# A decoder kernel's latent attention: the same instructions in another order

## The chip, the cores and the metric

The kernel runs on the 8 cores of one Trainium2 chip. Its time is the device time in microseconds of the slowest core.

## The reference

The reference is a decoder of two layers on x of shape (4, 256, 256), each layer with an attention, a cross attention to a context of shape (4, 256, 64) and a feed-forward part, all behind layer norms and added to x. The change is in the second layer's cross attention, a latent attention of 16 heads:

```python
q_hk = (hidden_q @ Wq.T).reshape(b, s, H, K)
q_big = jnp.einsum('bshk,hkq->bshq', q_hk, w_kc_q)
kv_rope = kv_c * cos[None] + _rotate_half(kv_c) * sin[None]
q_r = jnp.einsum('bshq,hqr->bhsr', q_big, W_qr)
k_r = jnp.einsum('bld,hdr->bhlr', kv_rope, W_kr)
scores = jnp.einsum('bhsr,bhlr->bhsl', q_r, k_r)
attn = jax.nn.softmax(scores, axis=-1)
ctx_c = jnp.einsum('bhsl,bld->bhsd', attn, kv_rope)
ctx_lat = jnp.einsum('bhsd,hkd->bshk', ctx_c, w_kc_kv)
out = ctx_lat.reshape(b, s, H * K) @ Wo.T
```

What follows is `x + out`, a layer norm and a mixture of 16 routed and 2 shared experts.

## The kernel before

Two cores share a batch element; each owns 128 of its 256 tokens. Weights are laid out for each core ahead and loaded by DMA into SBUF. All matmuls are float32. The weight products of the latent attention are folded: a query of 64 numbers per head and token comes from one product (`qe0`, `qe1`), and the output product takes a folded weight `W2` (`fw0` to `fw3`), so the attention stage itself is only scores, softmax, context and output.

Work is written out by hand in one order for each engine. On TensorE each piece of work has a name, and the names take the eight PSUM banks in turn (class `Banks`): a name waits until the earlier holder of its bank is copied out. Semaphores `filled` and `evacuated`, one of each per bank, carry the order between engines.

The 16 heads go in 8 pairs j. In the stage of the diff the pieces are:
- `sc` j: the scores of a pair, 128 x 512 in one bank (line 739; two pairs are issued together). It needs the queries `qe`.
- maximum of a pair on VectorE (line 1384), then two exponentials on ScalarE with the row sums (line 1027), which also free the bank.
- scaling of a pair on VectorE: a reciprocal (line 1391) and two multiplications (line 1395), in place in the buffers `PX`, of which there are six for eight pairs.
- `px` j: four transposes of a pair on TensorE (line 749), and their copy on ScalarE into `PXT` (line 1039).
- `cx` 0 and 1: the context of four pairs, on TensorE in two halves marked + and - (line 760), each half behind the copies of two pairs; copied by VectorE into `CT` (line 1408).
- `ex` 0: the output product, 8 pairs in one accumulation, in halves + and - of four pairs (line 769). The half + needs the copied `cx` 0, the half - the copied `cx` 1. VectorE adds the result to X (line 1409).

Before, one list `E_STEPS` sets the order on TensorE and on ScalarE (which acts on its `sc` and `px` entries), and `E_DVE` that on VectorE. SyncE's loads and GpSimd have no part in the stage. Behind it come layer norm 8 and the experts, whose weights have been loaded by then.

Of the kernel before, what the change touches and what calls it, by code (L numbers as in the profile page):

```python
# [18 lines left out]
ACT = mybir.ActivationFunctionType  # L19
AX = mybir.AxisListType  # L20

P = 128
# [45 lines left out]
def decoder_kernel(nc, t, out):  # L68
    NT = 2
    D = t["x"].shape[2]  # L70
# [4 lines left out]
    PAIRS = H // 2  # L75
# [22 lines left out]
    order += D_ORDER  # L98
    order += ["ft3", "ht71", "fw3", "qe0", "qe1"]

    E_STEPS = ["sc0", "sc1", "sc2", "sc3", "sc4", "sc5", "px0", "px1", "sc6", "sc7", "px2", "px3", "cx0+", "px4", "px5", "px6", "cx0-",
               "px7", "cx1+", "cx1-", "ex0+", "ex0-"]

    E_DVE = ["sc0", "sc1", "sc2", "sc3", "px0", "px1", "sc4", "sc5", "px2", "px3", "sc6", "sc7", "px4", "px5", "px6", "px7", "cx0-",
             "cx1-"]
    order += [name.strip("+") for name in E_STEPS if not name.endswith("-")]
    F_PAIRS = NE // 2
    F_ORDER = ["ht81", "lg", "gu0", "gu1"]
# [3 lines left out]
    banks = Banks(order)  # L112

    with ExitStack() as ctx:
# [13 lines left out]
        ident, causal, ones = const[:, 0:P], const[:, P:2 * P], const[:, 2 * P:3 * P]  # L128
# [40 lines left out]
        def carve(*shape, rows=P):  # L169
            n = int(np.prod(shape))  # L170
            v = arena[0:rows, at_col[0]:at_col[0] + n]
            at_col[0] += n
            assert at_col[0] <= ARENA, at_col
            if len(shape) == 1:
                return v
            names = "abcde"[:len(shape)]
            return v.rearrange(f"p ({' '.join(names)}) -> p {' '.join(names)}", **dict(zip(names, shape)))
# [53 lines left out]

        at_col[0] = 0
        QE = carve(PAIRS, P)
        PX_BUFS = 6
        PX = carve(PX_BUFS, 2, D)
        PXT = carve(PAIRS, 2, C, P)
        CT = carve(PAIRS, P)
        nmx = carve(H)
# [13 lines left out]
        filled = [sem(f"filled{b}") for b in range(8)]  # L252
# [14 lines left out]
        tile = lambda n: slice(n * P, (n + 1) * P)  # L267
# [69 lines left out]
        def _(pe):  # L337
# [139 lines left out]
            for name, w in (("aq", WQA), ("ak", WKA)):  # L477
                pb = fill(name)
                full(chunks(pb[:, 0:D], lambda c: w[:, c, :], lambda c: HT[:, c, :]), name)
            pb = fill("av")  # L480
            for n in range(NT):
                last = chunks(pb[:, n * DA:(n + 1) * DA], lambda c: HT[:, c, tile(n)], lambda c: WVA[:, c, :])
            full(last, "av")
            pe.wait_ge(loaded["kv"], 16)
            pb = fill("kv")
            pe.matmul(pb[0:DC, 0:D], wkT, ctxT, start=True, stop=True)
            for n in range(C):
                last = pe.matmul(pb[:, D + n * DC:D + (n + 1) * DC], ctxT[:, tile(n)], wkT, start=True, stop=True)
# [3 lines left out]
            pb = fill("at")  # L492
# [9 lines left out]
            pb = fill("wsum")  # L502
            full(pe.matmul(pb[:, 0:1], ones, col[:, 0:1], start=True, stop=True), "wsum")
            pe.wait_ge(loaded["gb"], 32)
            pb = fill("gb")
# [212 lines left out]
            for j in two:  # L718
                if j:
                    evac("ft3")  # L720
                pb = fill(f"qe{j}")
                for i in range(4):
                    last = chunks(pb[:, tile(i)], lambda c: Tall[:, c, tile(4 * j + i)], lambda c: HT[:, c, own_tokens])
# [3 lines left out]
            def context_step(kind, j, part):  # L727
                name = f"{kind}{j}"
                if kind == "sc":

                    if j % 2:
                        return
                    if j % 4 == 0:
                        evac(f"qe{j // 4}")
                    pair_banks, lasts = [fill(name), fill(f"sc{j + 1}")], [None, None]
                    for k in range(2):
                        for x in range(2):
                            rows = slice(x * DC, (x + 1) * DC)
                            lasts[x] = pe.matmul(pair_banks[x][:, k * D:(k + 1) * D], QE[rows, j + k, :], krT[rows, :],
                                                 start=True, stop=True)  # L740
                    for x in range(2):
                        full(lasts[x], f"sc{j + x}")
                    return
                elif kind == "px":
                    pe.wait_ge(s["px_scaled"], j + 1)
                    pb = fill(name)
                    for k in range(2):
                        for c in range(C):
                            last = pe.transpose(pb[:, tile(2 * k + c)], PX[:, j % PX_BUFS, k, c * P:(c + 1) * P], ident)  # L749
                elif kind == "cx":  # L750

                    pb = fill(name) if part == "+" else ps[:, banks.bank(name), :]
                    at = 4 * j + 2 * "+-".index(part)
                    for u in (at, at + 1):
                        evac(f"px{u}")
                    for i in (0, 1) if part == "+" else (2, 3):
                        for c in range(C):
                            for x in range(2):
                                u, k = 4 * j + 2 * (i // 2) + x, i % 2
                                last = pe.matmul(pb[x * DC:(x + 1) * DC, tile(i)], kr[:, c, :], PXT[:, u, k, c, :],  # L760
                                                 start=(c == 0), stop=(c == C - 1))
                else:
                    at = 4 * "+-".index(part)
                    pb = fill(name) if part == "+" else ps[:, banks.bank(name), :]
                    evac(f"cx{at // 4}")
                    if part == "-":
                        evac("fw3")
                    for p in range(at, at + 4):
                        last = pe.matmul(pb[:, 0:D], CT[:, p, :], W2[:, p, :], start=(p == 0), stop=(p == PAIRS - 1))  # L769
                if part != "+":  # L770
                    full(last, name)
# [8 lines left out]
            pb = fill("lg")  # L780
# [27 lines left out]
            for p in range(F_PAIRS):  # L808
                if p + 2 < F_PAIRS:
                    experts_in(p + 2)  # L810
                if p == 0:
                    pe.wait_ge(s["comb_ready"], 1)
                    pb = fill("cb")
# [5 lines left out]
        def _(act):  # L819
            own = Steps(act, act_steps)  # L820

            def full(name):
                act.wait_ge(filled[banks.bank(name)], banks.after(name))
                return ps[:, banks.bank(name), :]

            def evac(ins, name):
                own.mark(ins, evacuated[banks.bank(name)], banks.after(name))
# [36 lines left out]
            for n in two:  # L864
                act.wait_ge(s["amin_ready"], n + 1)
                a = amin[:, n * D:(n + 1) * D]
                own.mark(act.activation(a, a, ACT.Exp), s["aexp_ready"], n + 1)
            pb = full("av")
            own.step(act.mul(VV[:, 0, 0:DA], pb[:, 0:DA], prefix_on))
            evac(act.copy(VV[:, 1, 0:DA], pb[:, DA:2 * DA]), "av")  # L870
            pb = full("kv")
# [147 lines left out]
            def exps(j):  # L1019
                pb = full(f"sc{j}")  # L1020
                act.wait_ge(s["emax_ready"], j + 1)
                if j >= PX_BUFS:
                    before = f"px{j - PX_BUFS}"
                    act.wait_ge(filled[banks.bank(before)], banks.after(before))
                for k in range(2):
                    h = head_of(j, k)
                    ins = act.activation(PX[:, j % PX_BUFS, k, :], pb[:, k * D:(k + 1) * D], ACT.Exp, bias=nmx[:, h:h + 1],  # L1027
                                         accum_out=esum[:, h:h + 1])
                    if k:
                        evac(ins, f"sc{j}")  # L1030
                    else:
                        own.step(ins)

            for name in E_STEPS:
                kind, j = name[:2], int(name[2])
                if kind == "sc":
                    exps(j)
                elif kind == "px":
                    evac(act.copy(PXT[:, j].rearrange("p h c t -> p (h c t)"), full(name)), name)
            inverse_root((OWN,), eps_ln)  # L1040


# [2 lines left out]
            for p in range(F_PAIRS):  # L1045
                pb = full(f"gu{p}")
# [25 lines left out]
        def _(dve):  # L1072
            own = Steps(dve, dve_steps)

            def full(name):
                dve.wait_ge(filled[banks.bank(name)], banks.after(name))
                return ps[:, banks.bank(name), :]

            def evac(ins, name):
                own.mark(ins, evacuated[banks.bank(name)], banks.after(name))  # L1080
# [306 lines left out]
            def scale(j):  # L1387
                h0 = head_of(j, 0)
                total = esum[:, h0:h0 + 3:2]
                dve.wait_ge(evacuated[banks.bank(f"sc{j}")], banks.after(f"sc{j}"))  # L1390
                own.step(dve.reciprocal(total, total))
                own.settle()
                for k in range(2):
                    px = PX[:, j % PX_BUFS, k, :]
                    ins = dve.tensor_scalar(px, px, esum[:, head_of(j, k):head_of(j, k) + 1], None, ALU.mult)  # L1395
                    if k:
                        own.mark(ins, s["px_scaled"], j + 1)
                    else:
                        own.step(ins)

            for name in E_DVE:
                kind, j = name[:2], int(name[2])
                if kind == "sc":
                    maxima(j)
                elif kind == "px":
                    scale(j)
                elif kind == "cx" and name.endswith("-"):
                    evac(dve.tensor_copy(CT[:, 4 * j:4 * j + 4, :].rearrange("p a b -> p (a b)"), full(name[:3])), name[:3])
            evac(dve.tensor_tensor(X[:, OWN, :], full("ex0")[:, 0:D], X[:, OWN, :], ALU.add), "ex0")
            own.settle()  # L1410

# [167 lines left out]
```

## Time and profile before

| | |
|---|---|
| time, median of 3 runs | 179.03 us (178.62 to 179.17) |
| the profiled execution: time, span of its slowest core | 178.87 us, 177.0 us |
| spans of the 8 cores | 174.1 to 177.0 us |
| TensorE busy | 163.1 us (92% of the span) |
| VectorE busy | 99.1 us (56%) |
| ScalarE busy | 61.9 us (35%) |
| share of the chain that ended last: TensorE, VectorE, ScalarE | 80%, 13%, 3% |

The profile is of one execution, on the slowest core unless another is named. Busy shares are averages over stages with different limits. In the rows, PE is TensorE's matmuls, PEld its weight loads, DVE VectorE and ACT ScalarE. A line is of the kernel before. Times in the rows count from the start of the span.

### The profile page before, as it was taken

Reading aid. Unit: us, or ns where it says so; the run is one execution under the profiler, and the core shown is the slowest. Engines: PE = TensorE matmul, PEld = TensorE weight load, DVE = VectorE, ACT = ScalarE, POOL = GpSimd, SP = SyncE. Lnnn points to the kernel's source line nnn. Section 1 sums busy time; section 2 is a strip of 40 time slices with the busy share of each in tenths; the row PEclk is TensorE's granted clock in tenths of the full one; section 3 lists DMA queues with packets and bytes.
Section 4 is the critical chain, followed back from the end, with each engine's and each line's share of the span. In section 5 each row is a group of like instructions: output and inputs, shape, how many; then the busy total and the mean of one; then the engine's idle time right before and its main releaser. Section 6 shows DMA issues by size and latency. Waiting matters only on the chain.

```text
span 177.0 us, 3162 instructions; the slowest of 8 cores (174.1 to 177.0 us)
## 1 busy us (share of the span) xinstructions
PE 163.1 (92%) x1229; PEld 128.4 (73%) x1229; DVE 99.1 (56%) x279; ACT 61.9 (35%) x159; POOL 5.1 (3%) x14
## 2 busy tenths in 40 slices
PE   7899999898799999999999978979968997999993
PEld 7886787594698554795556666867935896999991
DVE  1547669886742427949250357340499335865654
ACT  2132334424332270314625326121299501522120
POOL 0000000003600000000000000000000000000000
PEclk9999999999999999999999999996999999999999
DMA  7899999999999980498000079900000000000000
GB/s 167 199 242 278 373 237 333 356 311 260 335 274 293 382 283 10 133 331 244 6 0 4 0 247 323 304 20 0 0 0 0 4 0 4 0 0 0 4 0 31
DMA packets 5243, 26.50 MB, mean 150 GB/s; under 512 B 984, under 2 KB 1581, under 8 KB 3373
## 3 DMA queue, kind: packets, MB, share of 16 engines
q1 hardware_dynamic: 5229, 26.30, 49.1%
q8 instruction: 10, 0.16, 0.4%
q14 instruction: 4, 0.03, 0.1%
HBM read 26.17 MB, written 0.13 MB: 149 GB/s over the span
## 4 chain that ended last, share of the span: by engine, by line
PE 80%; DVE 13%; ACT 3%; issue 2%; ACTq 0%; POOL 0%; DVEq 0%; POOLq 0%
PE ps L356 28%; PE ps L365 7%; PE ps L690 4%; PE ps L419 3%; PE ps L797 3%; PE ps L424 3%; DVE arena L1384 3%; DVE arena L1395 2%; PE ps L634 2%; PE ps L661 2%; PE ps L393 2%; PE ps L769 2%; PE ps L570 2%; PE ps L610 2%; PE ps L760 2%
## 5 line engine op out<-in xcount | busy, mean ns | idle before, releaser
L356 PEld LDWEIGHTS ps<-HT,dw 128*128 128x128 f32 x208 | 24.6, 192 | 0.8 <-issue 0.5
L356 PE MATMUL ps<-HT,dw 128*128 128x128 f32 x208 | 25.0, 276 | 0.0
L356 PE MATMUL ps<-dw,HT 128*128 128x512 f32 x48 | 22.6, 603 | 0.5 <-ACT HT L854 0.5
L365 PE MATMUL ps<-warm 128*128 128x128 f32 x96 | 16.0, 324 | 1.0 <-POOL warm L1055 1.0
L365 PEld LDWEIGHTS ps<-warm 128*128 128x128 f32 x96 | 14.6, 233 | 2.0 <-POOL warm L1055 1.0
L356 PEld LDWEIGHTS ps<-dw,HT 128*128 128x128 f32 x48 | 8.4, 190 | 8.4 <-issue 7.3
L836 ACT ACTIVATE nt<-mv,const 128x1 f32<-128x1 f32 (+1 forms) x11 | 3.2, 295 | 20.4 <-DVE mv L1093 20.3
L1303 DVE TENSOR_TENSOR arena<-ps,const 128x512 f32<-128x512 f32 x8 | 5.2, 686 | 9.2 <-PE ps L647 5.4
L1048 ACT ACTIVATE arena<-ps,fb 128x128 f32<-128x128 f32 x18 | 5.5, 365 | 13.4 <-PE ps L356 13.3
L1456 DVE SCALAR_TENSOR_TENSOR arena<-ps,fb,arena 128x128 f32<-128x128 f32 x18 | 5.4, 346 | 6.0 <-ACT arena L1048 6.0
L1027 ACT ACTIVATE arena<-ps,arena 128x256 f32<-128x256 f32 x16 | 7.4, 491 | 3.1 <-DVE arena L1384 3.0
L1472 DVE SCALAR_TENSOR_TENSOR X<-ps,CB,X 128x256 f32<-128x256 f32 x16 | 7.7, 484 | 1.1
L690 PE MATMUL ps<-dw,arena 128*128 128x256 f32 x32 | 7.3, 381 | 0.9 <-ACT arena L997 0.9
L797 PE MATMUL ps<-dw,arena 128*128 128x256 f32 x32 | 8.1, 380 | 0.0
L419 PEld LDWEIGHTS ps<-FB,arena 128*128 128x128 f32 x64 | 7.5, 192 | 0.6 <-issue 0.5
L419 PE MATMUL ps<-FB,arena 128*128 128x64 f32 x64 | 7.8, 275 | 0.0
L690 PEld LDWEIGHTS ps<-dw,arena 128*128 128x128 f32 x32 | 5.9, 190 | 1.8 <-issue 1.1
L749 PE MATMUL ps<-const,arena 128*128 128x128 f32 x32 | 5.2, 286 | 2.0 <-DVE arena L1395 1.8
L1310 DVE RECIPROCAL arena<-ps 128x512 f32<-128x512 f32 x2 | 6.6, 3327 | 0.6 <-PE ps L590 0.6
L1344 DVE TENSOR_REDUCE arena<-arena 128x4 f32<-128x512 f32 x4 | 2.6, 681 | 7.4 <-ACT arena L987 7.4
L1128 DVE COPY HT<-ps 128x256 f32<-128x256 f32 x5 | 2.1, 425 | 7.8 <-PE ps L375 7.8
L1088 DVE BATCH_NORM_STATS2 st<-X 128x6 f32<-128x256 f32 x10 | 4.2, 424 | 4.1 <-DMA X<-in_x 3.8
(222 smaller groups left out, 279.0 us busy)
## 6 DMA issues: line engine op xcount, KB each, us to landing
arena<-in_fold_out SPq DMA_DIRECT2D x4, 1152.0 KB, 11.6
dw<-in_ffn_in SPq DMA_DIRECT2D x3, 1024.0 KB, 8.6
arena<-in_fold_q SPq DMA_DIRECT2D x2, 1152.0 KB, 11.9
dw<-in_ffn_out SPq DMA_DIRECT2D x1, 2304.0 KB, 14.4
dw<-in_wv SPq DMA_DIRECT2D x4, 512.0 KB, 8.9
dw<-in_wg SPq DMA_DIRECT2D x4, 512.0 KB, 6.2
dw<-in_wo SPq DMA_DIRECT2D x1, 2048.0 KB, 12.7
dw<-in_ffn_in SPq DMA_DIRECT2D x1, 1536.0 KB, 6.7
```

What stands on the lines that cost most here:

```text
L356: last = pe.matmul(dst, lhsT(c), rhs(c), start=(c == 0), stop=(c == C - 1))
L365: pe.matmul(ps[:, banks.bank(name), 0:P], warm[:], warm[:], start=True, stop=True)
L419: last = pe.matmul(pb[:, c * HG * DC + j * DC:c * HG * DC + (j + 1) * DC], FOLD3[:, h, c * P:(c + 1) * P], FB[:, h % 2, h % 8 // 2, :], st ...
L424: last = pe.matmul(pb[(j % 2) * DC:(j % 2 + 1) * DC, (j // 2) * D:(j // 2 + 1) * D], FOLD3[:, h, D:D + DC], FOLD3[:, h, D + DC:], start=Tr ...
L690: last = pe.matmul(ps[:, banks.bank("dx"), 0:D], OT[:, h, :], WO[:, h, :], start=(h == 0), stop=(h == H - 1))
L797: last = pe.matmul(pb[:, e * D:(e + 1) * D], YC[:, 2 * p + e, :], FO[:, 2 * p + e, :], start=True, stop=True)
L1027: ins = act.activation(PX[:, j % PX_BUFS, k, :], pb[:, k * D:(k + 1) * D], ACT.Exp, bias=nmx[:, h:h + 1], accum_out=esum[:, h:h + 1])
L1048: own.mark(act.activation(Y[:, 2 * p + e, :], pb[:, tile(2 * e)], ACT.Gelu, bias=fb[:, 0, 2 * p + e:2 * p + e + 1]), s["y_ready"], 2 * p + ...
L1310: evac(dve.reciprocal(RC[:, quarter(j)], full(f"cu{j}")), f"cu{j}")
L1384: own.mark(dve.tensor_reduce(nmx[:, h0:h0 + 3:2], full(f"sc{j}").rearrange("p (k l) -> p k l", k=2), AX.X, ALU.max, negate=True), s["emax_ ...
L1456: ins = dve.scalar_tensor_tensor(out=YC[:, n, :], in0=pb[:, tile(2 * e + 1)], scalar=fb[:, 1, n:n + 1], in1=Y[:, n, :], op0=ALU.add, op1=A ...
L1472: ins = dve.scalar_tensor_tensor(out=x, in0=pb[:, e * D:(e + 1) * D], scalar=CB[:, 2 * p + e:2 * p + e + 1], in1=x, op0=ALU.mult, op1=ALU.add)
```

## The change

Three lists now stand where two stood: `E_STEPS` is TensorE's alone, `E_DVE` names maxima and scalings, and `E_ACT` exponentials and copies. The buffers `PX` become eight, and a wait of the exponentials goes with that. No instruction is added or taken away on TensorE, VectorE or ScalarE.

```diff
-    E_STEPS = ["sc0", "sc1", "sc2", "sc3", "sc4", "sc5", "px0", "px1", "sc6", "sc7", "px2", "px3", "cx0+", "px4", "px5", "px6", "cx0-",
-               "px7", "cx1+", "cx1-", "ex0+", "ex0-"]
-
-    E_DVE = ["sc0", "sc1", "sc2", "sc3", "px0", "px1", "sc4", "sc5", "px2", "px3", "sc6", "sc7", "px4", "px5", "px6", "px7", "cx0-",
-             "cx1-"]
+    E_STEPS = ["sc0", "sc1", "sc2", "sc3", "sc4", "sc5", "sc6", "sc7", "px0", "px1", "px2", "cx0+", "px3", "px4", "cx0-", "px5",
+               "px6", "cx1+", "px7", "ex0+", "cx1-", "ex0-"]
+
+    E_DVE = ["max0", "max1", "max2", "scale0", "max3", "scale1", "max4", "scale2", "max5", "scale3", "max6", "scale4", "max7",
+             "scale5", "scale6", "scale7", "cx0", "cx1"]
+    E_ACT = ["exp0", "exp1", "exp2", "exp3", "copy0", "exp4", "copy1", "exp5", "copy2", "exp6", "copy3", "exp7", "copy4",
+             "copy5", "copy6", "copy7"]
...
-        PX_BUFS = 6
-        PX = carve(PX_BUFS, 2, D)
+        PX = carve(PAIRS, 2, D)
...
-                if j >= PX_BUFS:
-                    before = f"px{j - PX_BUFS}"
-                    act.wait_ge(filled[banks.bank(before)], banks.after(before))
...
-            for name in E_STEPS:
-                kind, j = name[:2], int(name[2])
-                if kind == "sc":
+            for name in E_ACT:
+                j = int(name[-1])
+                if name.startswith("exp"):
                     exps(j)
-                elif kind == "px":
-                    evac(act.copy(PXT[:, j].rearrange("p h c t -> p (h c t)"), full(name)), name)
+                else:
+                    evac(act.copy(PXT[:, j].rearrange("p h c t -> p (h c t)"), full(f"px{j}")), f"px{j}")
```

## Rows read from the trace of the kernel before

**Rows 1.** The page: busy time, share of the span and instructions of each engine.

```profile
PE 163.1 (92%) x1229; PEld 128.4 (73%) x1229; DVE 99.1 (56%) x279; ACT 61.9 (35%) x159; POOL 5.1 (3%) x14
```

**Rows 2.** Spans and mean granted clock of two cores.

```profile
core 1: 175.5 us, clock 1.000
...
core 3: 177.0 us, clock 0.990
```

**Rows 3.** The chain of waits in the stage: start, length, engine and line.

```profile
127.18 2.48 DVE arena L1384 x4
...
136.52 0.63 DVE arena L1395 x2
...
137.19 0.66 PE ps L749 x4
...
141.35 3.67 PE ps L769 x16
...
145.04 0.44 DVE X L1409
```

**Rows 4.** Timeline of VectorE: start, length, instruction, and idle time before it.

```profile
129.59 0.15 DVE L1391 RECIPROCAL arena<-arena 128x2 f32<-128x2 f32 x1
...
136.32 0.16 DVE L1391 RECIPROCAL arena<-arena 128x2 f32<-128x2 f32 x1
...
137.05 0.16 DVE L1391 RECIPROCAL arena<-arena 128x2 f32<-128x2 f32 x1
137.24 0.62 DVE L1395 TENSOR_SCALAR arena<-arena 128x256 f32<-128x256 f32 x2
...
141.40 0.69 DVE L1408 COPY arena<-ps 128x512 f32<-128x512 f32 x1 [1.79 <-PE ps L760]
```

**Rows 5.** Timeline of ScalarE in the stage.

```profile
127.97 0.47 ACT L1027 ACTIVATE arena<-ps,arena 128x256 f32<-128x256 f32 x1 [3.04 <-DVE arena L1384]
...
131.13 0.51 ACT L1027 ACTIVATE arena<-ps,arena 128x256 f32<-128x256 f32 x1
131.49 0.24 ACT L1027 ACTIVATION_READ_ACCUMULATOR arena<-ps,arena 128x1 f32 x1
131.81 0.47 ACT L1027 ACTIVATE arena<-ps,arena 128x256 f32<-128x256 f32 x1
...
133.62 1.09 ACT L1039 COPY arena<-ps 128x512 f32<-128x512 f32 x2
134.57 0.52 ACT L1027 ACTIVATE arena<-ps,arena 128x256 f32<-128x256 f32 x1
...
139.49 0.59 ACT L1039 COPY arena<-ps 128x512 f32<-128x512 f32 x1 [0.52 <-PE ps L749]
```

**Rows 6.** Timeline of TensorE's matmuls (PE) and weight loads (PEld).

```profile
130.45 1.38 PE L749 MATMUL ps<-const,arena 128*128 128x128 f32 x8 [1.57 <-DVE arena L1395]
...
134.82 0.88 PEld L760 LDWEIGHTS ps<-arena,kr 128*64 128x64 f32 x16 [0.59 <-issue]
...
137.77 0.85 PEld L760 LDWEIGHTS ps<-arena,kr 128*64 128x64 f32 x16 [0.17 <-issue]
...
138.80 0.42 PEld L749 LDWEIGHTS ps<-const,arena 128*128 128x128 f32 x4 [0.17 <-issue]
...
139.38 1.73 PEld L760 LDWEIGHTS ps<-arena,kr 128*64 128x64 f32 x32 [0.17 <-issue]
...
141.28 3.32 PEld L769 LDWEIGHTS ps<-W,arena 128*128 128x128 f32 x16 [0.17 <-issue]
```

**Rows 7.** Busy time of each engine and granted clock (PEclk), in two stretches.

```profile
120.00:121.00 1.00, 1.00 (x8) 0.47 (x4) 0.16 (x1) 0.00 (x0) 0.00 (x0) 0.50 0.00 0
...
129.00:130.00 1.00, 0.00 (x0) 0.00 (x0) 0.96 (x4) 1.00 (x5) 0.00 (x0) 1.00 0.00 0
```

**Rows 8.** Timeline of TensorE ahead of the stage: core 3, then core 1.

```profile
119.63 1.98 PE L424 MATMUL ps<-arena 128*64 128x256 f32 x8
...
119.67 1.08 PE L424 MATMUL ps<-arena 128*64 128x256 f32 x8
```

More of the change, by code:

```diff
@@ L748, in context_step @@
                         for c in range(C):
-                            last = pe.transpose(pb[:, tile(2 * k + c)], PX[:, j % PX_BUFS, k, c * P:(c + 1) * P], ident)
+                            last = pe.transpose(pb[:, tile(2 * k + c)], PX[:, j, k, c * P:(c + 1) * P], ident)
                 elif kind == "cx":
@@ L1021, in exps @@
                 act.wait_ge(s["emax_ready"], j + 1)
-                if j >= PX_BUFS:
-                    before = f"px{j - PX_BUFS}"
-                    act.wait_ge(filled[banks.bank(before)], banks.after(before))
                 for k in range(2):
                     h = head_of(j, k)
-                    ins = act.activation(PX[:, j % PX_BUFS, k, :], pb[:, k * D:(k + 1) * D], ACT.Exp, bias=nmx[:, h:h + 1],
+                    ins = act.activation(PX[:, j, k, :], pb[:, k * D:(k + 1) * D], ACT.Exp, bias=nmx[:, h:h + 1],
                                          accum_out=esum[:, h:h + 1])
@@ L1393, in scale @@
                 for k in range(2):
-                    px = PX[:, j % PX_BUFS, k, :]
+                    px = PX[:, j, k, :]
                     ins = dve.tensor_scalar(px, px, esum[:, head_of(j, k):head_of(j, k) + 1], None, ALU.mult)
@@ L1401, in _ @@
             for name in E_DVE:
-                kind, j = name[:2], int(name[2])
-                if kind == "sc":
+                j = int(name[-1])
+                if name.startswith("max"):
                     maxima(j)
-                elif kind == "px":
+                elif name.startswith("scale"):
                     scale(j)
-                elif kind == "cx" and name.endswith("-"):
-                    evac(dve.tensor_copy(CT[:, 4 * j:4 * j + 4, :].rearrange("p a b -> p (a b)"), full(name[:3])), name[:3])
+                else:
+                    evac(dve.tensor_copy(CT[:, 4 * j:4 * j + 4, :].rearrange("p a b -> p (a b)"), full(name)), name)
             evac(dve.tensor_tensor(X[:, OWN, :], full("ex0")[:, 0:D], X[:, OWN, :], ALU.add), "ex0")
```

## The prediction

> **What bounds the kernel now.** I read the page's busy shares first [rows 1]: TensorE is busy 92% of the span, but that is an average, and the diff touches one stage only. Core 3 is the slowest core, with a span of 177.0 us [rows 2], and all times below are from it. The profiled execution took 178.87 us, 1.87 us more than its span; the median of the runs is 179.03, 0.16 above it. I sum in us on the span and lay the difference on 179.03.
>
> Next the chain of waits through the latent attention stage [rows 3]. It starts with the first maximum at 127.18 and ends with the addition to X at 145.04, 17.86 us. The reader is to see that it changes engine once: up to 137.15 it is all VectorE (maxima, reciprocals, scalings, back to back), then all TensorE to the end. So two things count: when TensorE gets to its last stretch of work, and whether this stretch stays without a hole.
>
> The timelines by engine give the rates. VectorE [rows 4]: four maxima take from 127.18 to 129.59, 0.60 us each; one pair's scaling takes 137.05 - 136.32 = 0.73; the last one ends at 137.86, 0.81 after its reciprocal began. ScalarE [rows 5]: eight exponentials start between 127.97 and 131.13, so 0.45 each and 0.90 for a pair, whose sum is read out 0.60 after its second began; two copies of transposed probabilities take the 0.95 from 133.62 to the next exponential, 0.475 each, and the second ends at 134.71, some 0.60 after its start. TensorE, by its weight loads [rows 6]: half of a context product (16 instructions) 138.80 - 137.77 = 1.03; the four transposes of a pair 0.58; both halves of the second context product 141.28 - 139.38 = 1.90; the output product and what follows to the addition 145.04 - 141.28 = 3.76, of which the 16 matmuls are 3.67 [rows 3], so 1.84 for half of it. Handovers: from a ScalarE copy's end to TensorE 0.11 (134.71 to 134.82), from the start of a pair's transposes to their copy 0.69 (138.80 to 139.49), from VectorE's scaling to TensorE 0.04 (137.15 to 137.19 [rows 3]), from the next start on TensorE to the VectorE copy of a finished context product 0.12 (141.28 to 141.40).
>
> **The change, part by part.** The instructions are the same in number and shape; so no engine's total changes, only holes can come or go.
>
> *Six probability buffers become eight.* This removes a wait of ScalarE's exponentials of pairs 6 and 7 for the transposes of pairs 0 and 1. In the trace the first of those exponentials starts right behind a copy, at 134.57, and nothing is idle before it [rows 5]: the wait was covered by that copy and costs nothing to lose. ScalarE's one hole, from about 131.57 to 131.81, is ahead of pair 4 and was for a maximum; in the new order that maximum comes sooner against its exponential. ScalarE was off the chain in either case.
>
> *Scores first on TensorE.* The pairs 6 and 7 now come straight behind the first six, in a time in which TensorE idled anyway: 1.57 us before the first transposes [rows 6]. Taking them out of the later stretch is a gain only if TensorE is the late one there; up to 134.82 it is not, as its weight loads idle 0.59 ahead of the first context product [rows 6]. I put both at nothing. The banks move with the order, and each new holder waits for one that is free long before: scores 6 and 7 for the two query banks, copied out before the first maximum.
>
> *Maxima and scalings in turn on VectorE.* The same 8 x 0.60 and 8 x 0.73. Scaling j needs the exponentials of pair j. Walked through in the new order, scalings 0 to 6 find theirs ready (scaling 0 with nothing to spare: 127.18 + 3 x 0.60 = 128.98 against 128.99 for the first sum, if that comes as it did before). Scaling 7 would start at 127.18 + 8 x 0.60 + 7 x 0.73 = 137.09. ScalarE's last exponential is later, below. Where VectorE waits there, 0.2 us, nothing hangs on it, as TensorE is behind.
>
> *Copies between exponentials on ScalarE.* ScalarE runs without a hole from 127.97. Copy 3 starts after seven pairs of exponentials and three copies: 127.97 + 7 x 0.90 + 3 x 0.475 = 135.70, and ends at 136.31; the last sum is read at 136.18 + 0.45 + 0.61 = 137.24. Each maximum is there 0.3 us or more before its exponential (the last: 127.18 + 8 x 0.60 + 5 x 0.73 = 135.63 against 136.18). Now the second half of the first context product, which needs it, stands on TensorE ahead of the transposes of pairs 5, 6 and 7.
>
> *TensorE's own order, and the output product in two halves.* From there, with the rates above:
> - second half of context 0: 136.31 + 0.11 = 136.42, to 137.45
> - transposes 5 and 6: to 138.03 and 138.61 (pair 4's are done by 135.9: copy 1 ends at 133.55, the first half of context 0 runs from 133.66 to 134.69, transposes 3 and 4 behind it)
> - first half of context 1 waits for copy 5: 137.45 + 0.69 + 0.59 + 0.11 = 138.84, to 139.87; a hole of 0.23
> - transposes 7: to 140.45 (their input was ready at 138.1)
> - first half of the output product: 142.29 (its input, the copied context 0, is there at 138.8, behind scaling 7)
> - second half of context 1: 143.32 (copy 7 is done at 141.15)
> - VectorE's copy of context 1: 143.44 to 144.13
> - second half of the output product from 144.17: to 146.01, the addition at 146.10.
>
> Against 145.04 that is +1.06 us. The reason can be told without the sum. In both orders TensorE has done transposes 7 and the first half of context 1 at about 140.4. Then the same three pieces are left. Before, the first half of the output product stood between the second half of context 1 and the second half of the output product, and its 1.84 us covered VectorE's copy. Now it stands ahead of both, so the handover 0.12 + 0.69 + 0.04 = 0.85 is bare. The cover bought in exchange is for the copy of transposes 7, which cost nothing before either, as the first half of context 1 (0.95) stood behind those transposes. The rest, 0.2, is the extra changes between kinds of work.
>
> Bounds, with copies between exponentials as the step that the trace doesn't show. If the three copies cost ScalarE nothing, copy 3 still waits for transposes 3: copy 1 would end at 133.1, the first context half at 134.2, transposes 3 be handed over at 134.9 and copy 3 end at 135.5, 0.8 earlier: +0.25. If each costs its lone 0.59 [rows 5] instead of 0.475, it ends 0.35 later: +1.4. Half a context product at 0.95 (1.90 / 2) instead of 1.03 at the two places behind the hole takes 0.16 off. I take 0.475, as it was measured with an exponential right behind the copy. Everything after the addition (layer norm, experts) is the same code behind the same hand-over, at the same pace. No DMA is moved.
>
> **The rivals.**
>
> *TensorE keeps up and the last scaling sets the end (faster).* If TensorE were free when scaling 7 is done, at 138.1, the new order would be good: 138.1 + 0.58 + 1.84 + 1.03 + 0.85 + 1.84 + 0.09 = 144.33, 0.7 earlier than before, 178.3 us. For this the work queued from the second half of context 0 on (1.03 + 1.16 + 1.03, and the hole) would have to start at 134.7, copy 3 to end at 134.6 instead of 136.31. The price turns from loss to gain where copy 3 ends at about 135.25. Against it: even copies that cost ScalarE nothing bring it to 135.5 only, so TensorE's own pieces would have to be shorter too. For it: the trace shows no copy between two single pairs, and no transposes right behind a context half other than the one at 138.80. 0.07.
>
> *The hole is hidden after all (no change).* TensorE's pieces overlap more in the new order than their starts in rows 6 say, and copies between exponentials come near to costing nothing: +0.25, 179.3 us. 0.13.
>
> *The clock falls.* TensorE would work in bursts in the first part, 0.58 us of transposes each 1.33 us (a maximum and a scaling), up to 133.6. In the trace the granted clock is 1.00 (2.4 GHz) there, although TensorE idled a whole microsecond of it [rows 7]. But ahead of the stage, on core 3, it was 0.50 (1.2 GHz) at 120 [rows 7]: the same 8 matmuls took 1.98 us where core 1 took 1.08 [rows 8], and core 3's span is longer than core 1's by 1.5 us [rows 2]. The same fall inside the stage or behind the new hole would give 179.03 + 1.1 + 1.5 = 181.6 us. 0.12.
>
> The Trainium skill ("TensorE: Matmul & The Clock Gate", section "A second HAM failure mode: psum-queue depth-cycling") says that short idles between groups of matmuls can make the clock swing between its two levels and cost throughput. By that rule this would be the likely case and the time 181.6; by the rows here, where the stage already idles so and keeps 1.00, the sum stays at +1.1.
>
> *The fall of core 3 goes elsewhere.* The time is that of the slowest core, and core 3 leads by that 1.5 us. Were the fall absent in most runs after, the loss would be more than paid: 179.03 - 1.5 + 1.1 = 178.6. The code up to there is unchanged, and the three runs lie within 0.55 us, so I take it to be there in some core each time. 0.05.
>
> **The numbers.** The forecast as summed holds 0.63 of the chance, 180.1 us, its own range 179.5 to 180.6. A measurement of this kernel can tell 0.3%, 0.54 us, from no change. Faster: the 0.07 of the first rival, and half of the last's 0.05, which lies 0.4 below: 0.10. Same: the no-change 0.13 and the other half of the last: 0.16. Slower: 0.63 of the forecast, whose lower edge would just be told from no change, and 0.12 of the clock, less 0.01 for that edge: 0.74. The range reaches down to 178.7, into the no-change case and part of the faster one, and up to 181.4, most of the way to the clock case.
>
> **What the changed profile would show.** Right: the stretch from the first maximum to the addition 18.9 us instead of 17.86; VectorE without holes up to scaling 6; copy 3 ending some 8.3 us after the first exponential, and TensorE's second half of context 0 right behind it; a hole of some 0.8 us on TensorE, released by VectorE's copy of the context, ahead of its last eight output matmuls. Wrong: copy 3 done over 1 us earlier than that; transposes 7 starting within 0.2 us of scaling 7; the output product's 16 matmuls without a hole; or a granted clock under 1.00 between the first maximum and the experts.

## The result and the profile after

The changed kernel took 181.61 us (median of 4 runs, 180.42 to 203.24) against 179.10 us (178.62 to 179.93) for the kernel before beside it: a ratio of 1.014, interval 1.0073 to 1.0206. On a later chip it took 181.32 against 178.83, 1.0117 (1.0070 to 1.0164). It is slower, by 1.2% to 1.4%, and by more than the 1.06 us of the sum. The first median lies 0.2 us above the range of the prediction. In one run of the changed kernel (203.24) and in most runs of experiments e5 to e8 some cores ran some 20 us longer at a lower clock throughout: the medians count such runs, the ratios of the experiments leave out these and all others over 1.5% above the fastest of their kernel (the rest are called comparable), and of such profiles only the undisturbed cores are read. The first ratio is that of the two medians, 181.61 / 179.10. The three runs beside the 203.24 are 180.42, 180.84 and 182.38, on average 181.21 against 179.19, so +2.0 us, with their middle one inside the range. How far above +1.06 the change lies is told better by the later chip: 180.79 against 178.58 over the comparable runs, +2.2.

First the view of spans and clocks of the changed kernel. Before, core 3 alone was under 1.00 [rows 2].

```profile
core 0: 175.4 us, clock 1.000
core 1: 176.9 us, clock 0.990
...
core 3: 176.9 us, clock 0.988
core 4: 178.6 us, clock 0.977
core 5: 178.0 us, clock 0.978
core 6: 176.8 us, clock 0.987
core 7: 176.6 us, clock 0.998
```

The stage (start of the first maximum to start of the addition to X) in both profiles, from the timelines of VectorE, by core:

| core | 0 | 1 | 2 | 3 | 4 | 5 | 6 | 7 |
|---|---|---|---|---|---|---|---|---|
| before | 17.86 | 17.86 | 17.86 | 17.86 | 17.86 | 17.86 | 17.86 | 17.85 |
| changed | 19.07 | 19.90 | 19.88 | 19.89 | 20.05 | 20.05 | 20.05 | 19.08 |

So there are two prices. Cores 0 and 7 pay 1.21 us, the six others 2.02 to 2.19. From the addition to the end all cores take 32.0 to 32.2 us in both kernels.

**At full clock** (granted clock 1.00 through the whole stage). The timelines of core 0, changed: TensorE, then ScalarE (its first exponential and copy 3), then VectorE (first maxima, scaling 7, copy of context 1, addition).

```profile
130.90 1.09 PE L761 MATMUL ps<-arena,kr 128*64 128x128 f32 x16 [0.56 <-ACT arena L1037]
...
133.70 1.09 PE L761 MATMUL ps<-arena,kr 128*64 128x128 f32 x16 [0.69 <-ACT arena L1037]
134.73 1.09 PE L750 MATMUL ps<-const,arena 128*128 128x128 f32 x8
136.15 1.09 PE L761 MATMUL ps<-arena,kr 128*64 128x128 f32 x16 [0.33 <-ACT arena L1037]
137.18 0.66 PE L750 MATMUL ps<-const,arena 128*128 128x128 f32 x4
137.67 1.89 PE L770 MATMUL ps<-W,arena 128*128 128x256 f32 x8
139.49 1.09 PE L761 MATMUL ps<-arena,kr 128*64 128x128 f32 x16
141.38 1.99 PE L770 MATMUL ps<-W,arena 128*128 128x256 f32 x8 [0.79 <-DVE arena L1406]
```

```profile
125.12 0.47 ACT L1025 ACTIVATE arena<-ps,arena 128x256 f32<-128x256 f32 x1 [3.04 <-DVE arena L1382]
...
132.86 0.70 ACT L1037 COPY arena<-ps 128x512 f32<-128x512 f32 x1
```

```profile
124.34 1.89 DVE L1382 TENSOR_REDUCE arena<-ps 128x2 f32<-128x512 f32 x3 [0.36 <-PE ps L740]
...
134.52 0.17 DVE L1389 RECIPROCAL arena<-arena 128x2 f32<-128x2 f32 x1 [0.19 <-ACT arena L1025]
...
140.63 0.69 DVE L1406 COPY arena<-ps 128x512 f32<-128x512 f32 x1 [4.70 <-PE ps L761]
143.41 0.42 DVE L1407 TENSOR_TENSOR X<-ps,X 128x256 f32<-128x256 f32 x1 [2.09 <-PE ps L770]
```

Read from the first maximum at 124.34: copy 3 starts 7.74 after the first exponential (forecast 7.73), the second half of context 0 at +9.36 (forecast 9.24), and scaling 7 at +10.18 behind a wait of 0.19 (forecast 0.2). As forecast, TensorE stands idle for 0.79 ahead of the last half of the output product, for VectorE's copy of context 1. Before, this copy ran beside the output product and nobody waited for it [rows 3, 4].

**With a lower clock.** Core 4 is the slowest. Its chain of waits in the second part of the stage:

```profile
132.51 0.49 ACT arena L1037
...
133.13 1.97 PE ps L761 x16
135.10 1.06 PE ps L750 x4
...
136.19 0.59 ACT arena L1037
...
136.91 1.09 PE ps L761 x16
...
143.85 0.70 DVE arena L1406
...
144.59 2.01 PE ps L770 x8
```

The 16 matmuls of the first half of context 0 take 1.97 us where those of core 0 took 1.09. Transposes 3 come late with it, copy 3 starts at +9.62 instead of +8.52 from the first maximum, and the second half of context 0 at +10.34 instead of +9.36: 0.98 late, just what the stage ends late. Busy time and granted clock (the third number from the end) say why. First core 4:

```profile
130.00:132.00 2.00, 0.73 (x5) 0.49 (x6) 1.96 (x7) 2.00 (x10) 0.00 (x0) 1.00 0.00 0
132.00:134.00 2.00, 1.45 (x12) 1.24 (x14) 1.93 (x7) 2.00 (x9) 0.00 (x0) 0.73 0.00 0
134.00:136.00 2.00, 2.00 (x17) 1.67 (x14) 1.93 (x8) 1.30 (x5) 0.00 (x0) 0.50 0.00 0
```

and core 0, with the same work:

```profile
128.00:130.00 2.00, 0.96 (x7) 0.73 (x8) 1.97 (x7) 2.00 (x8) 0.00 (x0) 1.00 0.00 0
130.00:132.00 2.00, 1.45 (x21) 1.06 (x19) 1.93 (x8) 2.00 (x9) 0.00 (x0) 1.00 0.00 0
132.00:134.00 2.00, 1.31 (x14) 1.11 (x16) 1.93 (x9) 2.00 (x9) 0.00 (x0) 1.00 0.00 0
```

Transposes 0 to 2 of core 4 are one group of 0.66 us each 1.33 us:

```profile
129.28 0.66 PE L750 MATMUL ps<-const,arena 128*128 128x128 f32 x4 [0.15 <-DVE arena L1393]
130.61 0.66 PE L750 MATMUL ps<-const,arena 128*128 128x128 f32 x4 [0.66 <-DVE arena L1393]
131.93 0.66 PE L750 MATMUL ps<-const,arena 128*128 128x128 f32 x4 [0.67 <-DVE arena L1393]
```

Behind the third of them, 5.7 to 6.8 us after the first maximum, the granted clock fell to 0.50 (1.2 GHz) on six cores, while it stayed 1.00 (2.4 GHz) on two. The Trainium skill ("TensorE: Matmul & The Clock Gate", section "A second HAM failure mode: psum-queue depth-cycling") says that frequent short idles between groups of matmuls make the clock go back and forth between its two levels; the fall agrees with this trace, where it came behind idle times of 0.66 us, but each of the six cores fell only once in the stage.

Cores 4 and 5 had fallen once more, ahead of the stage at 118 to 123 us, as core 3 had before [rows 7]; they alone have both and are the slowest. One such fall takes the mean clock of a core from 1.00 to about 0.990. Over all comparable runs on the later chip a core was under 0.9925 in 59 of 192 core runs of the kernel before and in 30 of 48 of the changed one. There the slowest core's span is 178.98 us on average against 176.77: +2.21. The order is 1.21 of it, and the rest, 1.0, is laid on the clock.

### The profile page after: what moved, and what is told of

Its sections match the earlier page's. It is cut to its first block, busy times and chain, and to the rows that moved or that the text cites. A ratio compares the mean times of both kernels' runs of the same rounds, so it can differ in the third digit from the quotient of the medians.

```text
span 178.6 us, 3162 instructions; the slowest of 8 cores (175.4 to 178.6 us)
## 1 busy us (share of the span) xinstructions
PE 164.1 (92%) x1229; PEld 129.7 (73%) x1229; DVE 98.7 (55%) x279; ACT 61.9 (35%) x159; POOL 5.0 (3%) x14
## 4 chain that ended last, share of the span: by engine, by line
PE 81%; DVE 8%; ACT 6%; issue 3%; ACTq 0%; POOL 0%; DVEq 0%; POOLq 0%
PE ps L357 28%; PE ps L366 7%; PE ps L691 4%; PE ps L420 3%; PE ps L761 3%; PE ps L798 3%; PE ps L425 3%; ACT arena L1025 2%; PE ps L635 2%; PE ps L662 2%; PE ps L394 2%; PE ps L770 2%; PE ps L571 2%; PE ps L611 2%; PE ps L376 1%
```

## The experiments

All times are medians with the ratio to the kernel before on the same chip: 178.89 us for e1 to e4, 178.83 for e9 to e12. A "fall" is one of the granted clock to 0.50. "Falls in the stage" are counted on the profiles, one execution each, over undisturbed cores; the last column counts mean clocks under 0.9925 wherever the fall was, over all comparable runs. "Ahead of the stage" below means behind layer norm 7, at 118 to 124 us. Some profiles show a core with one more fall, at about 18 us, in code that no edit here touches (three cores of e3, one each of e4, e9, e10, e11 and e12), and many show one in the last 2 us of the span, behind the last matmul, where it costs nothing.

| | time, ratio (interval) | stage at full clock | stage with a fall | falls in the stage | core runs under 0.9925 |
|---|---|---|---|---|---|
| before | | 17.86 | | 0 of 8 | 75 of 248, 59 of 192 |
| e1 old tail | 179.23, 1.0031 (0.9994 to 1.0068) | 17.56 to 17.60 | 18.55, 18.56, 19.65 | 3 of 8 | 54 of 80 |
| e2 warm gaps | 180.25, 1.0067 (1.0028 to 1.0105) | 19.12 to 19.17 | | 0 of 8 | 24 of 80 |
| e3 scores first | 179.38, 1.0005 (0.9965 to 1.0046) | 17.86 | 18.12 to 18.38 | 6 of 8 | 30 of 64 |
| e4 warm norm 7 | 177.72, 0.9955 (0.9930 to 0.9981) | 17.86 | | 0 of 8 | 12 of 88 |
| e5 tail and warm | | 17.63 to 17.65 | | 0 of 6 |  |
| e6 tail only | | 18.72 | | 0 of 6 |  |
| e7 changed again | | 19.07 | 19.90 to 20.07 | 4 of 6 |  |
| e8 changed, warm norm 7 | | 19.08 | 19.90 to 20.05 | 3 of 6 |  |
| e9 turns only | 179.25, 1.0026 (0.9992 to 1.0059) | 17.89 to 17.91 | | 0 of 8 | 35 of 88 |
| e10 as e5 | 177.53, 0.9937 (0.9909 to 0.9966) | 17.65 | | 0 of 8 | 7 of 96 |
| e11 changed | 181.32, 1.0117 (1.0070 to 1.0164) | 19.07 | 19.85 to 20.06 | 3 of 8 | 30 of 48 |
| e12 as e4 | 177.53, 0.9935 (0.9911 to 0.9959) | 17.85 | 18.04 | 1 of 8 | 14 of 96 |

**e1: the changed kernel with the old end of TensorE's list.**

```diff
-               "px6", "cx1+", "px7", "ex0+", "cx1-", "ex0-"]
+               "px6", "px7", "cx1+", "cx1-", "ex0+", "ex0-"]
```

> The changed kernel with one edit: TensorE's list ends as before (transposes 7, both halves of context 1, then both halves of the output product). Theory (order): the bare copy of context 1, 0.85 us, and the changes between kinds of work are what the changed order costs at full clock; the stage from the first maximum to the addition then takes 18.0 us on cores whose granted clock stays 1.00, instead of 19.07. Theory (clock): this edit leaves the burst pattern of transposes 0 to 2 alone, so the clock still falls in most cores in the stage and adds 0.8 to 1.0 us to theirs; total about 180.5 us. Rival (the hole itself lets the clock fall): no core falls in the stage, total about 179.2 us.

At full clock the stage is 17.57 us on core 0: 1.5 under the changed one, and 0.29 under before, where 18.0 was expected. The total of 180.5 was missed with it: it came out at 179.2. TensorE on core 0:

```profile
136.24 1.09 PE L761 MATMUL ps<-arena,kr 128*64 128x128 f32 x16 [0.68 <-ACT arena L1037]
137.26 1.53 PE L750 MATMUL ps<-const,arena 128*128 128x128 f32 x12
138.72 2.04 PE L761 MATMUL ps<-arena,kr 128*64 128x128 f32 x32
140.69 3.72 PE L770 MATMUL ps<-W,arena 128*128 128x256 f32 x16
```

The three pairs of transposes stand together, 1.46 us for the three and not 3 x 0.58, nothing waits for a copy between them, and all 16 output matmuls are one piece. So the new first part is by itself worth a little; it was the tail that lost. Falls in the stage stayed in three cores and cost 0.98 in two of them (in the third the clock stayed low twice as long, and it cost 2.1), 54 of 80 core runs were under 0.9925, and the total gained nothing over before. Order and clock are two prices.

**e6: the kernel before with only the new end of the list.**

```diff
-               "px7", "cx1+", "cx1-", "ex0+", "ex0-"]
+               "cx1+", "px7", "ex0+", "cx1-", "ex0-"]
```

> The kernel before with only the end of TensorE's list changed: first half of context 1, transposes 7, first half of the output product, second half of context 1, second half of the output product. Theory (order): context 1's copy stands bare, 0.85 us, and a little for the changes between kinds of work: the stage takes 18.7 to 18.85 us at full clock instead of 17.86, on every core, with no fall in the stage; total about 179.8 us. Rival (the copy is hidden unless the early part is turned too): 17.9 us.

18.72 us on each undisturbed core, +0.86, with no fall in the stage. TensorE on core 1:

```profile
138.88 1.89 PE L769 MATMUL ps<-W,arena 128*128 128x256 f32 x8
140.71 1.09 PE L760 MATMUL ps<-arena,kr 128*64 128x128 f32 x16
142.59 1.99 PE L769 MATMUL ps<-W,arena 128*128 128x256 f32 x8 [0.79 <-DVE arena L1408]
```

From the last context half's start to the last output half is 142.59 - 140.71 = 1.88, of which 1.03 is the half itself: the bare handover of 0.85. This is the main term of the forecast, measured without the rest of the change.

**e2: the changed kernel with the gaps of the first part filled.**

```diff
+            E_WARM = {"px1": ("px1", 2), "px2": ("px2", 2), "cx0+": ("cx0", 2), "cx0-": ("px5", 2)}
             for name in E_STEPS:
+                if name in E_WARM:
+                    keep_warm(*E_WARM[name])
                 context_step(name[:2], int(name[2]), name[3:])
```

> The changed kernel with two idle matmuls (0.48 us) put on TensorE ahead of each of transposes 1, transposes 2 and the two halves of context 0, in time in which it only waited. Theory (clock): the fall in the stage comes from TensorE's short bursts there; with the gaps filled the granted clock stays 1.00 in the stage on all cores, the stage takes 19.1 us on each of them, and the total is 0.7 to 1.2 us under the changed kernel's 181.6, some 180.4 us. Rival (the falls are something else, as another core's load or chance): falls in the stage stay in about 6 of 8 cores and the total stays at 181.6 or rises.

TensorE on core 4 (each idle matmul counts as two in the rows):

```profile
128.32 0.66 PE L750 MATMUL ps<-const,arena 128*128 128x128 f32 x4 [0.15 <-DVE arena L1396]
128.81 0.61 PE L366 MATMUL ps<-warm 128*128 128x128 f32 x4
129.64 0.65 PE L750 MATMUL ps<-const,arena 128*128 128x128 f32 x4 [0.22 <-DVE arena L1396]
```

The idle time ahead of transposes 1 shrank from 0.66 to 0.22 us, no core fell in the stage, and it took 19.12 to 19.17 us on all eight. So the idle times between the short bursts of transposes are what lets the clock fall, and filling them costs 0.05 to 0.1. The runs agree: 24 of 80 core runs were under 0.9925, as few as before, and the slowest core's span is 178.04 us on average against 176.85 for the kernel before beside it. This +1.19 is about the price of the order (1.26 to 1.31 in this kernel at full clock), and that of the falls is gone from it. The total came out at 180.25, near the 180.4 that was expected. Four cores fell ahead of the stage in this profile, which the edit doesn't touch.

**e3 and e9: which part of the new order thins TensorE out?** e3 moves only the scores of pairs 6 and 7 on TensorE, in the kernel before (with eight buffers and ScalarE's own list kept); e9 keeps TensorE's old list in the changed kernel.

```diff
-    E_STEPS = [..., "sc5", "px0", "px1", "sc6", "sc7", "px2", ...]
+    E_STEPS = [..., "sc5", "sc6", "sc7", "px0", "px1", "px2", ...]
```

> The kernel before, with only TensorE's scores of pairs 6 and 7 moved ahead of all transposes, and eight probability buffers; all else in the order of before. At full clock the stage stays at 17.9 us, as these scores were not waited for. Theory (clock): taking 0.95 us of matmuls out of the time of the transposes is what lets the clock fall; falls in the stage in several cores, 0.8 to 1.0 us each, total 179.8 to 180.3 us. Rival (the turns of maxima and scalings on VectorE space the transposes, and only that lets the clock fall): no fall in the stage, 179.1 us.

Six of eight cores fell in the stage, where none had in the profile before, and the two others took 17.86 us. TensorE on core 1 now idles 1.26 us between two pairs of transposes, where the scores stood:

```profile
128.94 1.38 PE L750 MATMUL ps<-const,arena 128*128 128x128 f32 x8 [0.70 <-DVE arena L1396]
131.59 1.38 PE L750 MATMUL ps<-const,arena 128*128 128x128 f32 x8 [1.26 <-DVE arena L1396]
```

In stretches of 2 us, core 4 of e3, and then core 1:

```profile
130.00:132.00 2.00, 0.74 (x7) 0.46 (x5) 1.93 (x8) 1.92 (x10) 0.00 (x0) 0.99 0.00 0
132.00:134.00 2.00, 2.00 (x12) 1.41 (x12) 1.97 (x6) 2.00 (x9) 0.00 (x0) 0.50 0.00 0
```

```profile
130.00:132.00 2.00, 0.74 (x7) 0.50 (x5) 1.93 (x8) 1.92 (x9) 0.00 (x0) 1.00 0.00 0
132.00:134.00 2.00, 1.55 (x19) 1.11 (x19) 1.96 (x6) 2.00 (x9) 0.00 (x0) 1.00 0.00 0
```

The fall costs 0.3 to 0.5 us here and 0.8 to 1.0 in the changed order. Over its comparable runs 30 of 64 cores were under 0.9925, 47% against 30%. The total, 1.0005, doesn't show the 0.4% that was expected. The ratio leaves out the longest executions, among them the profiled one of 180.29 us (whose three slowest cores fell at 18 us too), so it may understate the price; but the total by itself shows none, and the mechanism is told by the cores alone.

e9's edit is `E_STEPS` as before, in the changed kernel:

> The changed kernel with TensorE's whole list as before: only VectorE's maxima and scalings in turn, ScalarE's copies between exponentials, and eight buffers. From the measured rates the stage takes 17.9 to 18.1 us at full clock (TensorE is the late engine from pair 6 on). Theory (clock: it is the scores' place that matters): with scores 6 and 7 back between the transposes TensorE is busier there and no core, or one, falls in the stage; total about 179.2 us. Rival (the rhythm of the scalings, one transposes each 1.33 us, lets it fall): falls in the stage in some cores.

No core fell in the stage, which took 17.90 us. By the runs 35 of 88 cores were under 0.9925 against 59 of 192, 40% against 31%, which at such numbers leaves open whether there were a few more falls. Nor do these counts tell e9's 40% from e3's 47%, so the contrast between the two rests on the profiles. The profiles of all kernels without idle matmuls in these gaps say the same: with the scores of pairs 6 and 7 moved ahead (changed, e1, e3, e7, e8, e11) 25 of 44 undisturbed cores fell in the stage, with them between the transposes (before, e4, e6, e9, e12) 1 of 38. The end of the list, which e9 also has from before, makes no difference to this: e1 has it too, and three of eight cores fell. The turns of the scalings don't do it as long as the scores stand between the transposes, as on core 0 of e9:

```profile
129.58 0.66 PE L750 MATMUL ps<-const,arena 128*128 128x128 f32 x4 [0.66 <-DVE arena L1393]
130.16 1.14 PE L740 MATMUL ps<-krT,arena 64*128 64x256 f32 x8
```

**e4 and e12: the kernel before with four idle matmuls behind layer norm 7.**

```diff
-    WARM_HT = [0, 0, 0, 0, 0, 0, 0, 0, 10]
+    WARM_HT = [0, 0, 0, 0, 0, 0, 0, 4, 10]
```

> The kernel before with four idle matmuls (0.96 us) on TensorE ahead of the transposes behind layer norm 7, where it waited 1.08 us. Theory: the clock fall on core 3 at 119 to 123 us comes behind this gap and is what sets the time of before; filled, no core falls there and the total drops by 1.0 to 1.5 us to about 177.8 us. Rival (some core falls anyway, or the filling delays the transposes): the total stays within 0.5 us of 179.1.

> Once more the kernel before with four idle matmuls ahead of the transposes behind layer norm 7, beside the others on one chip: 0.4% to 0.5% under before, no fall ahead of the stage. Rival: it differs by chip, within 0.3%.

In neither profile did a core fall ahead of the stage, and both totals drop: 0.45% and 0.65%, 0.8 and 1.2 us. Over all profiles, 21 of 68 undisturbed cores fell there without this edit and 0 of 36 with it (e4, e5, e8, e10, e12). On core 3 of e12 the idle matmuls lie in the gap and the transposes follow at once:

```profile
118.13 1.11 PE L365 MATMUL ps<-warm 128*128 128x128 f32 x8
119.38 0.41 PE L375 MATMUL ps<-const,HN 128*128 128x128 f32 x2
119.72 1.08 PE L424 MATMUL ps<-arena 128*64 128x256 f32 x8
```

The same core did fall in the stage, in the order of before, and lost 0.19 us by it (18.04 against 17.85). There VectorE was the late engine in the kernel before [rows 3].

**e8: the changed kernel with that edit.**

> The changed kernel with four idle matmuls ahead of the transposes behind layer norm 7. Theory: the falls ahead of the stage go, those in the stage stay and set the time: the total is 0.5 to 1.0 us under that of the changed kernel. If both falls came from one cause, the falls in the stage go too and the stage is 19.07 us on all cores.

No undisturbed core fell ahead of the stage, three of six fell in it. They are two events, each with its own gap. Whether the total drops by 0.5 to 1.0 us stays open, as too few of its runs can be compared.

**e7 and e11: the changed kernel again.**

> The changed kernel as it is, on the same chip as the other experiments and in more runs, so that its share of cores with a fall in the stage can be counted. Theory: 1.0 to 1.4% over before, falls in the stage in more than half of the cores; the slowest core of a run is one with a fall in the stage, often one with a fall ahead of it too. Rival (the first measurement met a bad chip): falls in the stage in few cores, +0.7%.

> Once more the changed kernel as it is, beside the others on one chip. Theory: stage 19.07 us at full clock, 19.9 to 20.05 with a fall in it, in more than half of the cores; total 1.0% to 1.4% over before. Rival: fewer falls on this chip, +0.7%.

In e7 four of six undisturbed cores fell in the stage. e11 gave 1.0117. Three of eight cores of its profile fell in the stage, fewer than half, as against six of eight at first: the expectation of more than half missed there. Core 0, with falls ahead of the stage and in it and one at 18 us, was the slowest at 180.1 us.

**e5 and e10: a version with the good parts.** The changed kernel with the edits of e1, e2 and e4.

> The changed kernel with three edits together: TensorE's list ends as before, idle matmuls in the four gaps of the first part, and four idle matmuls ahead of the transposes behind layer norm 7. Theory (order and clock are separate prices and add up): the stage takes 17.6 us on every core, 0.25 under the kernel before, no core falls to half clock ahead of or in the stage, and the total is that of the kernel before with the same four idle matmuls (0.45% under before) less 0.25: about 177.5 us, some 0.6% under before. Rival (the idle matmuls delay the transposes): a stage of 17.9 us or more, and no gain over the kernel before with warm layer norm 7.

> Once more the changed kernel with the end of TensorE's list as before, idle matmuls in its four gaps, and four ahead of the transposes behind layer norm 7, for its time on another chip. The stage was 17.63 to 17.65 us on each undisturbed core. Theory: the total is 0.2 us under the kernel before with the same warm layer norm 7, about 177.5 us, 0.6% to 0.8% under before. Rival: the 0.2 us is lost in what differs between cores, total as the kernel before with warm layer norm 7.

The stage is 17.63 to 17.65 us on every undisturbed core, no core fell behind layer norm 7 or in the stage, 7 of 96 core runs of e10 were under 0.9925, and e10 took 177.53 us, 0.63% under before; the changed kernel beside it was 1.2% over. But e12 took the same 177.53 us beside it, with a stage 0.2 longer. Over the runs the mean span of a core is 174.82 against 174.96, and the mean of the slowest core 175.81 against 175.76. The new first part's 0.2 us is there on a core and isn't seen in the slowest of eight: by the total, e10's rival held.

## Why the prediction was wrong, point by point

- **The sign and the order's price held.** The sum was +1.06; at full clock the stage rose by 1.21. The bare copy of context 1, put at 0.85, measured 0.85, and in e6, without the rest of the change, the stage rose by 0.86. The rest was undersized by 0.15. Copy 3 took 0.70 and not 0.61 at its place in an unbroken stream, most of the 0.12 by which the second half of context 0 came late; transposes 7 gave part of it back (0.49 from 137.18 to 137.67, not 0.58), so that the last half of the output product began at +17.04 against a forecast of +16.99. That half, begun on an idle TensorE, then took 143.41 - 141.38 = 2.03 to the addition and not 1.93.
- **The step that failed is "Scores first on TensorE ... I put both at nothing."** The 0.95 us of scores were not waited for, and e3's full-clock cores show 17.86 us without them. But they were what kept TensorE busy between the transposes. Moved into the time before, they left idle times there, and in e3, where little else is moved, six of eight cores fell to 1.2 GHz; in e9, with TensorE's old list back and the scores between the transposes, none did; in e2, with idle matmuls in their stead, none did. Work that nobody waits for was costed by its time on the path alone.
- **The clock rival had 0.12 and was the case.** One of the prediction's own signs of being wrong was "a granted clock under 1.00 between the first maximum and the experts", and six of eight cores showed it. The reason given against it was one stretch [rows 7] in which TensorE idled 1 us and kept 1.00. In the order of before, scores and two pairs of transposes followed at once (1.38 us from 130.45 [rows 6]); in the new one three gaps follow, two of 0.66 and one of 0.56. A row that shows the clock surviving one gap was taken for one that shows it surviving a pattern. In the changed order (first profile, e7, e8, e11) 16 of 28 cores fell in the stage, in kernels that keep the scores of pairs 6 and 7 between the transposes and all else of the first part (before, e4, e6, e12) 1 of 30.
- **Its price was mis-sized, and its bearing on the slowest core.** 1.5 us was taken from the fall ahead of the stage; in the stage it cost 0.8 to 1.0. And it was added once, to a core that was taken as given. With more than half of the cores falling in the stage, the slowest core is one that fell in both places, or had the longest way there: +2.2 on average. That the median of 181.61 is the rival's 181.6 to the tenth is luck: its sum was +2.6, and the comparable runs give +2.0 and +2.2, made of 1.21 for the order and about 1.0 for the falls in the stage.
- **The other rivals.** TensorE did not keep up with scaling 7: on core 0 that ended at about 134.52 + 0.81 = 135.33 and transposes 7 started at 137.18. The hole was not hidden (0.79 bare). That core 3's fall ahead of the stage sets the time of before was right as a mechanism: e4 and e12 take 0.8 and 1.2 us off by removing it.
- **Other steps.** Eight buffers cost nothing (17.86 on e3's full-clock cores), and e9's turns of maxima, scalings and copies made the stage 0.04 longer.

## What to carry to other kernels

A matmul that nobody waits for may still be what holds TensorE's clock up; before moving it, look at what is left between the groups where it was, and count on the slowest core, which collects the falls of several places. Between a product and the copy of its result that the next product needs, keep a piece of independent work: moved ahead of both, it covers nothing. And fill a gap of about 1 us behind a layer norm with idle matmuls: here that alone was worth 0.45% and 0.65%.

## What the runs showed of the hardware

- A fall in the stage cost 0.2 us (e12, one core), 0.3 to 0.5 (e3) or 0.8 to 1.0 (changed, e1), by the order that it met.
- ScalarE's 128x512 copy takes 0.59 us alone [rows 5], and in an unbroken stream of exponentials and copies on core 0 of the changed kernel 0.62, 0.65, 0.68, 0.70 and 0.72 in turn, while the next instruction starts 0.46 to 0.47 behind each of the first four.
- Four transposes took 0.49 us to the next start with the output product behind them (core 0 of the changed kernel), and 0.58 ahead of a context half [rows 6].
- Half of the output product took 1.82 us from its start to the next start behind other matmuls (137.67 to 139.49). Its second half, with the handover to the addition, took 2.03 when TensorE had stood idle, and before, where it followed the first at once, an estimated 3.76 - 1.82 = 1.94.
